# The fourth graph-attention layer: weights times features as seven block products instead of eight

### What does this kernel compute?

```python
def _gat_layer(x, W, a_src, a_dst, b, src, dst, n_nodes):
    h = x @ W
    e_src = h @ a_src
    e_dst = h @ a_dst
    e = jax.nn.leaky_relu(e_src[src] + e_dst[dst], NEG_SLOPE)
    m = jax.ops.segment_max(e, dst, num_segments=n_nodes)
    w = jnp.exp(e - m[dst])
    z = jax.ops.segment_sum(w, dst, num_segments=n_nodes)
    alpha = w / z[dst]
    out = jax.ops.segment_sum(h[src] * alpha[:, None], dst, num_segments=n_nodes)
    return out + b
...
h = jax.nn.relu(_gat_layer(x, W1, att_src1, att_dst1, b1, src, dst, n_nodes))
out = _gat_layer(h, W2, att_src2, att_dst2, b2, src, dst, n_nodes)   # the fourth attention layer
...
x = x + _L1_gnn_ref(...) + _L1_mix_ref(...)[0]
x = x + _L1_ffn_ref(_layernorm(x, axis=-1)[None], ...)[0]
```

### What was edited?

The group's product is cut into two by two blocks: sources 0 to 4 and 5 to 9 on the contraction, the two target tiles, and the two feature halves of 385 columns (column 384 in both; the column of ones is the last). Seven block products of five matmuls stand in place of eight. DVE makes four sums of weight blocks for each group (one in place), and four differences of feature blocks once. Parts that several outputs share are not added in PSUM from further products: DVE copies the raw bank to SBUF while TensorE goes on accumulating in the same bank, and adds the later parts to the copies. A group uses three banks, and products wait until DVE has read the bank before. The maximum and the masking for the next group, and its weight sums, are issued by DVE between these reads; statistics and scales come at the end of each group as before. ScalarE's work is unchanged but for the number of the bank it waits for.

```diff
@@ -118,7 +118,7 @@
             for g in range(5):
                 V.extend((("acc", 2, g, 0), ("sum", g), ("acc", 2, g, 1), ("acc", 2, g, 2)))
         else:
-            V.extend(("acc", layer, g, i) for g in range(5) for i in range(4))
+            V.extend(("acc", layer, g, i) for g in range(5) for i in "bca")
 
     turned("ln0", range(5))
     keys = [("key", i) for i in range(NKEY)]
@@ -365,6 +365,9 @@
         ASROW_1 = [mem(F_AT + 12500, N), mem(F_AT + 3750, N)]
         ASROWS = [ASROW_0, ASROW_1, ASROW_1, ASROW_1]
         TURNED = [mem(C_AT + 6250, 2, 250), mem(C_AT + 6750, 2, 250), mem(F_AT + 11536, 2, 250)]
+        HNT = [mem(F_AT + 10000, 5, HALF + 1)] + [mem(XT_AT + i * 1925, 5, HALF + 1) for i in range(3)]
+        ES0, ES1, ES3 = (mem(W_AT + i * 625, 5, T) for i in range(3))
+        RAW = mem(ROW_AT + D, 3, HALF + 1)
         WSUM = [ROW[3][:, i * 250:(i + 1) * 250] for i in range(2)]
         WRCP = mem(C_AT + 7250, 250)
         WA_PART = [[mem(F_AT + at + i * n, n) for i in range(2)]
@@ -465,6 +468,8 @@
         as_saved, asrow_loaded = sem("source_rows_saved"), [sem(f"source_rows_loaded{i}") for i in range(2)]
         prow_saved, prow_turned = sem("target_rows_saved"), sem("target_rows_turned")
         prow_loaded = [sem(f"target_rows_loaded{i}") for i in range(2)]
+        hn_sums, weight_sums_made = sem("hn_sums_made"), sem("weights_summed_in_blocks")
+        spread_filled, spread_read = sem("spread_parts_filled"), sem("spread_parts_read")
         slopes_made, larger_made = sem("slopes_made"), sem("larger_made")
         et_made, et_used = sem("weights_made"), sem("weights_used")
         et_summed, xt_made = sem("weights_summed"), sem("next_input_made")
@@ -755,16 +760,39 @@
             def gat1(layer):
                 gat_front(layer)
                 pe.wait_ge(a_drained, A_AT[("h", layer, NT - 1, 1)] + 1)
+                low, high = slice(0, 5), slice(5, 10)
+                tile = [slice(0, T), slice(T, 2 * T)]
+                n = HALF + 1
+                col = [slice(0, n), slice(HALF, D + 1)]
+                right = [HN1[0:T, low, col[0]], HN1[0:T, high, col[0]], HN1[0:T, high, col[1]],
+                         HNT[2][0:T], HNT[0][0:T], HNT[1][0:T], HNT[3][0:T]]
                 for g in range(5):
-                    pe.wait_ge(et_made, 80 + (layer - 2) * 5 + g + 1)
-                    for tt in range(2):
-                        for p in range(2):
-                            b = fill("V", ("acc", layer, g, 2 * tt + p))
-                            n = HALF + p
-                            for j in range(NT):
-                                last = mm(b[0:T, 0:n], ET1[g % 2][0:T, j, tt * T:(tt + 1) * T],
-                                          HN1[0:T, j, p * HALF:p * HALF + n], j == 0, j == NT - 1)
-                            last.then_inc(v_filled, 1)
+                    et = ET1[g % 2]
+                    left = [et[0:T, low, tile[0]], et[0:T, high, tile[0]], ES3[0:T], et[0:T, high, tile[1]],
+                            ES0[0:T], ES1[0:T], et[0:T, low, tile[1]]]
+                    bank_b, bank_c, bank_a = (fill("V", ("acc", layer, g, i)) for i in "bca")
+
+                    def product(i, b, done, begin=False):
+                        for e in range(5):
+                            last = mm(b[0:T, 0:n], left[i - 1][:, e, :], right[i - 1][:, e, :], begin and e == 0, e == 4,
+                                      share=True)
+                        last.then_inc(done, 1)
+
+                    pe.wait_ge(et_made, 85 + g + 1)
+                    product(1, bank_a, spread_filled, True)
+                    pe.wait_ge(weight_sums_made, g + 1)
+                    product(5, bank_b, spread_filled, True)
+                    pe.wait_ge(hn_sums, 1)
+                    pe.wait_ge(spread_read, 4 * g + 1)
+                    product(6, bank_a, spread_filled)
+                    pe.wait_ge(spread_read, 4 * g + 2)
+                    product(3, bank_b, v_filled)
+                    pe.wait_ge(spread_read, 4 * g + 3)
+                    pe.wait_ge(hn_sums, 3)
+                    product(7, bank_a, spread_filled)
+                    product(2, bank_c, v_filled, True)
+                    pe.wait_ge(spread_read, 4 * g + 4)
+                    product(4, bank_a, v_filled)
 
             gat4(0)
             pe.wait_ge(v_drained, V_AT[("acc", 0, H0 - 1, 4)] + 1)
@@ -1120,7 +1148,7 @@
                 n = 80 + (layer - 2) * 5 + i
                 act.wait_ge(a_drained, A_AT[("p", layer, 0, 1, 2)] + 1)
                 if i >= 2:
-                    act.wait_ge(v_filled, V_AT[("acc", layer, i - 2, layer if layer == 2 else 3)] + 1)
+                    act.wait_ge(v_filled, V_AT[("acc", layer, i - 2, 2 if layer == 2 else "a")] + 1)
                 cols = slice(i * 250, (i + 1) * 250)
                 for j in range(NT):
                     act.activation(ET1[i % 2][0:T, j, :], PROW_1[0][0][0:T, cols], ACT.Exp, bias=ASC[0:T, 0, j:j + 1])
@@ -1719,20 +1747,75 @@
                     dve.wait_ge(slopes_made, n + 1)
                     dve.tensor_tensor(ET1[g % 2][0:T], ET1[g % 2][0:T], E21[0:T], ALU.max).then_inc(larger_made, 1)
 
-                def drain_group(g):
-                    for tt in range(2):
-                        t = 2 * g + tt
-                        dve.wait_ge(v_filled, V_AT[("acc", layer, g, 2 * tt)] + 1)
-                        b0 = bank(("acc", layer, g, 2 * tt))
-                        dve.wait_ge(v_filled, V_AT[("acc", layer, g, 2 * tt + 1)] + 1)
-                        b1 = bank(("acc", layer, g, 2 * tt + 1))
-                        r = RS[0:T, 2 * tt:2 * tt + 1]
-                        now(dve.reciprocal(r, b1[0:T, HALF:HALF + 1]))
-                        for p, b in enumerate((b0, b1)):
-                            o = Y[0:T, t, p * HALF:(p + 1) * HALF]
-                            dve.wait_ge(y_loaded[g], 64)
-                            dve.scalar_tensor_tensor(o, b[0:T, 0:HALF], r, o, ALU.mult, ALU.add).then_inc(v_drained, 1)
-                        dve.wait_ge(v_drained, count[0])
+                def weights(n, g):
+                    dve.wait_ge(larger_made, n + 1)
+                    et = ET1[g % 2][0:T]
+                    dve.scalar_tensor_tensor(et, et, 1.0, CT[0:T, :, g * 250:(g + 1) * 250], ALU.min,
+                                             ALU.mult).then_inc(et_made, 1)
+
+                def block_sums(n, g):
+                    dve.wait_ge(et_made, n + 1)
+                    et = ET1[g % 2][0:T]
+                    a11, a12, a21, a22 = (et[:, 5 * j:5 * j + 5, i * T:(i + 1) * T] for i in range(2) for j in range(2))
+                    now(dve.tensor_tensor(ES0[0:T], a21, a22, ALU.add))
+                    step(dve.tensor_tensor(ES1[0:T], ES0[0:T], a11, ALU.subtract))
+                    now(dve.tensor_tensor(a21, a11, a21, ALU.subtract))
+                    dve.tensor_tensor(ES3[0:T], a12, ES1[0:T], ALU.subtract).then_inc(weight_sums_made, 1)
+
+                hn = [[HN1[0:T, 5 * i:5 * i + 5, j * HALF:j * HALF + HALF + 1] for j in range(2)] for i in range(2)]
+
+                def feature_sum(i, a, b):
+                    dve.tensor_tensor(HNT[i][0:T], a, b, ALU.subtract).then_inc(hn_sums, 1)
+
+                def spread(g):
+                    n = 85 + g + 1
+                    bank_b, bank_c, bank_a = (bank(("acc", layer, g, i)) for i in "bca")
+                    y = [[Y[0:T, 2 * g + tt, p * HALF:(p + 1) * HALF] for p in range(2)] for tt in range(2)]
+                    r00, r11, r01 = (RAW[0:T, i] for i in range(3))
+                    r = [RS[0:T, 2 * tt:2 * tt + 1] for tt in range(2)]
+                    wide = slice(0, HALF + 1)
+
+                    def part(i):
+                        dve.wait_ge(spread_filled, 4 * g + i)
+
+                    part(1)
+                    dve.tensor_copy(r00, bank_a[0:T, wide]).then_inc(spread_read, 1)
+                    if g == 0:
+                        dve.wait_ge(hn_sums, 1)
+                        feature_sum(2, hn[1][0], HNT[1][0:T])
+                    part(2)
+                    dve.tensor_copy(r11, bank_b[0:T, wide]).then_inc(spread_read, 1)
+                    if g == 0:
+                        feature_sum(3, hn[1][1], hn[0][1])
+                    part(3)
+                    dve.tensor_copy(r01, bank_a[0:T, wide]).then_inc(spread_read, 1)
+                    if g < 4:
+                        larger(n, g + 1)
+                    dve.wait_ge(spread_read, 4 * g + 3)
+                    dve.wait_ge(v_filled, V_AT[("acc", layer, g, "b")] + 1)
+                    dve.tensor_tensor(r01, r01, bank_b[0:T, wide], ALU.add).then_inc(v_drained, 1)
+                    if g < 4:
+                        weights(n, g + 1)
+                    part(4)
+                    dve.tensor_tensor(r11, r11, bank_a[0:T, wide], ALU.add).then_inc(spread_read, 1)
+                    if g < 4:
+                        block_sums(n, g + 1)
```

(37 more changed lines are left out.)

### Where does the old version spend its time?

The page is one execution under the profiler, slowest core; times in us unless marked ns, Lnnn a source line. Parts: engine busy times, 40 slices in busy tenths (PEclk is TensorE's granted clock), DMA queues, the critical chain, the costliest instruction groups (busy, mean ns, idle before and its releaser), DMA issues.

```text
span 2624.1 us, 26650 instructions
## 1 busy us (share of the span) xinstructions
PE 2554.6 (97%) x10594; PEld 1815.0 (69%) x10594; DVE 1586.3 (60%) x2708; ACT 769.3 (29%) x1291; POOL 346.9 (13%) x197
## 2 busy tenths in 40 slices
PE   7999999999999997999999999999999999999999
PEld 4667667658966996777777775565755786556676
DVE  4456471789948996988888998254342561341422
ACT  1143343006733763222222221430002331332000
POOL 0888888000000000000000000000000000000000
PEclk9999999999999998999999999999999999999999
DMA  9232313543020406000120003100450100213201
GB/s 257 26 43 14 50 2 50 140 157 114 20 80 27 110 1 215 1 0 1 72 102 0 24 24 122 64 1 1 119 160 18 37 1 1 64 36 126 87 24 59
DMA packets 139168, 160.74 MB, mean 61 GB/s; under 512 B 96618, under 2 KB 108484, under 8 KB 137516
## 3 DMA queue, kind: packets, MB, share of 16 engines
q1 hardware_dynamic: 68323, 158.60, 19.5%
q0 software_dynamic: 70720, 0.43, 2.8%
HBM read 122.75 MB, written 35.87 MB: 60 GB/s over the span
## 4 chain that ended last, share of the span: by engine, by line
PE 52%; DVE 7%; ACT 2%; issue 1%; DMA 0%; SPq 0%; DVEq 0%; ACTq 0%
PE psum L521 51%; DVE arena L1864 2%; DVE arena L1865 1%; DVE arena L1866 1%; PE psum L532 0%; DVE arena L1857 0%; ACT arena L1126 0%; ACT arena L1131 0%; ACT arena L1015 0%; DVE arena L1519 0%; DVE arena L1930 0%; DVE arena L1361 0%; DVE arena L1863 0%; DVE arena L1856 0%; DVE arena L1889 0%
## 5 line engine op out<-in xcount | busy, mean ns | idle before, releaser
L521 PE MATMUL psum<-arena 128*125 128x384 f32 (+12 forms) x9762 | 2453.4, 413 | 33.9 <-DMA arena<-in_ffn_w 7.2
L521 PEld LDWEIGHTS psum<-arena 128*125 128x125 f32 (+3 forms) x9762 | 1719.4, 188 | 744.1 <-issue 134.7
L2279 POOL DMA_INDIRECT count_matrix<-arena x170 | 342.2, 2013 | 121.5 <-DVE arena L1458 59.6
L1864 DVE RECIPROCAL arena<-arena 128x500 f32<-128x500 f32 x60 | 196.7, 3278 | 2.1
L1613 DVE CUSTOM_DVE_ANT_0 arena<-arena 125x1250 bf16<-125x1250 bf16 (+1 forms) x100 | 139.2, 1458 | 11.7 <-DMA arena<-source_rows 7.1
L2289 POOL MEMSET arena<- 125x60 f32 x1 | 0.2, 211 | 1039.6 <-PE psum L521 1039.6
L1698 DVE TENSOR_TENSOR arena<-arena 125x1250 f32<-125x1250 f32 x80 | 116.3, 1453 | 12.9 <-ACT arena L1108 12.2
L1105 ACT ACTIVATE arena<-arena 125x1250 f32<-125x1250 f32 x80 | 106.9, 1336 | 54.5 <-PE psum L521 54.3
L1701 DVE SCALAR_TENSOR_TENSOR arena<-arena 125x1250 f32<-125x1250 f32 x80 | 116.9, 1461 | 2.8
L1015 ACT ACTIVATE arena<-psum 128x250 f32<-128x250 f32 (+1 forms) x102 | 40.6, 495 | 231.4 <-PE psum L532 230.9
L1248 ACT ACTIVATE arena<-psum,arena 128x250 f32<-128x250 f32 x120 | 49.3, 465 | 199.0 <-PE psum L521 199.0
(11 more groups left out here) (226 smaller groups left out, 1437.2 us busy)
## 6 DMA issues: line engine op xcount, KB each, us to landing
arena<-in_ffn_w SPq DMA_DIRECT2D x3, 4608.0 KB, 14.8
residual<-arena SPq DMA_DIRECT2D x30, 336.0 KB
arena<-residual SPq DMA_DIRECT2D x30, 336.0 KB
arena<-target_rows SPq DMA_DIRECT2D x12, 610.4 KB
arena<-in_gat_w SPq DMA_DIRECT2D x3, 2304.0 KB, 10.9
arena<-residual SPq DMA_DIRECT2D x10, 672.0 KB
residual<-arena SPq DMA_DIRECT2D x10, 672.0 KB
count_matrix<-arena SPq DMA_DIRECT2D x2, 3125.0 KB, 26.5
```

The source lines that it names most:

```text
L521: return pe.matmul(o, lhsT, rhs, start=start, stop=stop, skip_group_check=share)
L1864: now(dve.reciprocal(t_, t_))
L2279: pool.indirect_dma_start(counts[k], bass.IndirectOffsetOnAxis(ap=IDX_I[0:T, c:c + 1].bitcast(U32), axis=0), COUNT_I[0:T, c:c + 1], None, ...
```

### How long did it take before?

| | before |
|---|---|
| median of three runs | 2624.5 us (2624.4 to 2626.75) |
| profiled execution, its time / its span | 2625.9 us / 2624.1 us |
| PE busy | 2554.6 us (97%) |
| DVE busy | 1586.3 us (60%) |
| ACT busy | 769.3 us (29%) |
| chain that ended last | PE 52%, DVE 7%, ACT 2% |
| 2300 to 2350 us, inside the layer's accumulation | PE 50.00, DVE 21.22, ACT 14.28 us busy; granted clock 1.00 |

### What was expected?

TensorE was taken to bound the fourth layer's accumulation: 2624.5 us, less 16.15 for fewer products, plus 4.2 for one late copy and 1 for bank switches, gives 2613.5 us, range 2608 to 2619.5.

### Did it help?

New time over old: 0.9964, so close to no change.

| | before | after |
|---|---|---|
| median | 2625.17 us (6 runs, 2624.4 to 2626.75) | 2616.11 us (6 runs, 2614.22 to 2616.8) |
| ratio | | 0.9964, 95% interval 0.9952 to 0.9975 |
| span of the profiled execution | 2624.1 us | 2614.6 us |
| from the first product of the layer's accumulation to the first matmul of the next stage | 2266.60 to 2395.91 us: 129.31 us | 2266.30 to 2386.48 us: 120.18 us |
| from there to the end of the span | 228.19 us | 228.12 us |

All of it lies in the accumulation of the fourth layer, which lost 9.13 us; ahead of it and behind it nothing changed by more than 0.3 us.

What follows compares the result with a forecast made beforehand.

Steps and rivals of the forecast that it cites:

- TensorE as the bound: Fourth layer's accumulation: TensorE sets the pace at 0.646 us a product; 35 instead of 40 products a group save 16.15 us.
- switches between banks: Fourth layer's accumulation on TensorE: changing between banks was to add 1 us to the kernel's time.
- DVE's added work fits behind the products: Fourth layer's groups: DVE needs about 17.6 us a group, under TensorE's 22.6 us; the feature sums at the start just fit.
- The one late copy: Fourth group's third product: TensorE stands 4.2 us for the first raw part's copy, behind a scale that waits for ScalarE.
- The tail: After the accumulation's last product: what follows stays behind the next matmuls, with no change in time.
- The other side: Every group, not one, meets a late copy of 4.2 us; kernel about 2629 us; chance of slower 0.05.

### Why was the prediction right, and which term it lacked?

**The cause of the outcome.** The kernel became faster because TensorE, which bounds the fourth layer's accumulation, has 175 products to run instead of 200 (a product is one 125x125 block of weights with 384 or 385 columns of features). With only DVE's scale for the first four tiles (two short instructions for the layer norm that follows) moved out of the way, the accumulation took 113.42 us instead of the 129.31 us before: 15.89 us for 25 products. With five products a group put back as mere repetition, it grew by 16.26 us over the change. The change as made keeps 9.13 us of this, since one wait of DVE takes 6.76 us back: 2.37 us because TensorE then runs for a while at half its clock, and the other 4.39 us for the pause itself. The gap in the trace is 4.15 us; the 0.24 us between are what is left over, probably the emptying and filling of TensorE around the gap, which no run separates.

**TensorE as the bound, 0.646 us a product, 16.15 us gained.** Right; 15.89 us are gained with the scale out of the way, and 16.26 us are lost with 25 products put back. The forecast took 1 us off for switches between banks. With the scale out of the way only 0.26 us are missing (16.15 - 15.89), and no run shows how much of that is the switches: half of the products had 384 columns before, and all have 385 now.

**DVE's added work fits behind the products.** Right. The durations of a group's passes were estimated to add up to 17.6 us and add up to 17.4; DVE is busy 16.4 to 16.5 us of 22.66, as the records overlap. The copies of raw parts took 0.555 us (0.61 expected), the sums of weight blocks 0.80 to 0.81 us (0.75 expected). Each bank was to be read one to two us before TensorE wants it back. That was too little: in a steady group the copy of the first raw part ends at 2293.08 us, and TensorE wants its bank when the next block product is done, about 2.7 us later (DVE's next copy, which waits for that product, starts at 2295.76). In a steady group DVE waits for TensorE twice for 2.68 us. The differences of feature blocks that DVE makes once at the start, 2.15 us each, fitted too: no gap stands in the first group.

**The one late copy.** Right in place and cause, and close in size. The scale for the first four tiles waits for ScalarE's last exponentials and a table load; the copy of the fourth group's first raw part is queued behind it. With the scale moved behind the copies the gap was gone. Forecast: TensorE stands for 4.2 us; measured 4.15 us. That it came so close is in part luck, as two small errors cancel. Counted from the third group's end, where DVE begins with its last bank, DVE was to get to the scale after 9.7 us and end the copy after 10.7; in the trace after the change the scale starts after 9.53 us, the copy ends after 10.4, and TensorE begins again after 10.5. The two block products ahead of the gap end after 6.4 us instead of 6.5. The table load took 1.28 us. The Trainium skill, "ScalarE: Activation LUTs", section "What ACT_TABLE_LOAD costs", has about 1283 ns for the load, and the trace agrees. The further 1380 ns of drain that the section counts with a switch do not show here: the last exponential ends at 2342.64 us, the load starts at 2342.66, and the next activation at 2343.95.

**What the pause does to the clock.** This term was missing, and it is the step that failed. The forecast's sum took the 60 products behind the pause at 0.646 us and put what the pause does to them at nothing. The granted clock fell to 0.50 (1.2 of 2.4 GHz) while TensorE stood, and stayed there until 2350 us, 4.8 us after it had begun again. With the pause filled by six repeated products, and the copy as late as before, the clock stayed at 1.00 and the same 60 products took 39.08 instead of 41.45 us. The Trainium skill, "TensorE: Matmul & The Clock Gate", section "What's actually happening", says that recent activity sets the clock between these two levels; the trace agrees, with 0.50 behind the gap of 4.15 us and 1.00 where the gap is 0.27 us.

**The sum.** 16.15 less the 0.26 missing, less 4.39 for the pause, less 2.37 for the clock is 9.13 us, which is what the accumulation lost. The forecast of 2613.5 us had 11 us; it took 0.7 us too much off for the bank switches, and was 0.2 us too cheap at the pause and 2.4 us too cheap at the clock; it started from a time of before that the larger set of runs put 0.7 us higher (2625.17 against 2624.5). The measured 2616.11 us is 2.6 us above the forecast and lies in its range, 2608 to 2619.5 us.

**The tail.** What stands behind the last product was to keep its length. Right: from the end of the accumulation to the end of the span it is 228.19 us before and 228.12 us after.

**The other side.** A late copy in every group, which by the forecast would have made the kernel slower, did not come: the only gap within the accumulation is the one of 4.15 us.

### What carries over to other kernels?

Trading products for vector work paid in full here, where TensorE bounds the stage and each bank is read before TensorE wants it back: 15.9 us for 25 products, with DVE busy 16.5 of 22.66 us a group. Look for whatever else stands in the queue of the engine that now hands banks back: a wait that cost nothing while TensorE had spare banks (6.88 us of DVE before) becomes a pause of TensorE when banks are read in the middle of a group, and moving that scale of two instructions behind the copies brought the kernel to 0.9939 of its time before, instead of 0.9964. Price a pause of TensorE by more than its length where the clock falls in it: 4.15 us of standing cost 6.76 us.

### What did the runs show of the hardware?

The granted clock fell from 1.00 to 0.50 within TensorE's pause of 4.15 us, with busy stretches on both sides, and 4.8 us of work behind it ran at the lower level. In the run with five products a group put back the pause was 4.16 us and did the same: the clock was 0.50 over the first 4.7 us behind it. A gap of 1.46 us ahead of the same stage, and one of 0.27 us where the pause was filled, left the clock at 1.00. Each of these figures comes from one trace. Four DVE passes over 125x625 took 0.80 to 0.81 us each, 3.23 us in all, and one over 125x2500, as many elements, took 2.75 us: 0.48 us more for four small passes than for one.
